# Pair blocks of a recommendation tower: from split fp32r matmuls to paired float32 matmuls on half the rows each

## The chip, the cores and the metric

One core of one Trainium2 chip runs the whole program. The metric is the device time of one execution in microseconds (us). In the profile PE is TensorE, PEld its weight loads, DVE VectorE, ACT ScalarE, POOL GpSimd, and SPq, ACTq, POOLq are the DMA issues of SyncE, ScalarE and GpSimd.

## What is computed

512 samples, 32 embedding tables with rows of 64 floats. For each of the 496 pairs of fields i < j the bilinear form of the two embeddings is taken; with 16 dense features that gives 512 inputs to a small MLP.

```python
e = stack([tbl_f[ids[:, f]] for f in range(32)], axis=1)      # 512 x 32 x 64
p, q = e[:, ids_x, :], e[:, ids_y, :]                         # all pairs i < j, 496 of them
z = einsum('bpj,bpj->bp', einsum('bpi,pij->bpj', p, w), q)    # w: 496 x 64 x 64
h = concatenate([z, dense_ctx], axis=1)                       # 512 x 512
h = maximum(h @ W_top1 + b_top1, 0)                           # 512 -> 512
h = maximum(h @ W_top2 + b_top2, 0)                           # 512 -> 256
y = h @ W_top3
```

## The kernel before

Everything is held transposed: partitions are embedding elements, the free axis is the batch of 512. The fields are taken in 16 pairs m (fields 2m and 2m+1; the code calls this index m).

**Fields.** Eight indirect DMAs (`L413`, GpSimd) per m bring 128 rows of one table each into `gathered` (a ring of four m's). TensorE turns them over by four transposes (`L607`) into a PSUM slot, and ScalarE copies the slot: once whole to `e_pairs[:, m]` (`L441`), and then so that each field stands as high part (fp32r) and low part (the rest) on the two halves of the partitions in `e_parts` (`L442` to `L454`, with the subtraction `L510` on VectorE).

**Weights.** SyncE loads w in groups g of four fields (`L361`), copies part of it to the other half of the partitions (`L368`), and waits before it reuses a buffer. Chunks of four rows are split into `w_high` (ScalarE, `L465`) and `w_low` (VectorE for m below 8, GpSimd from 8 on, `L346`).

**Blocks.** A block (m, i) multiplies field i with the weights of both pairs (i, 2m) and (i, 2m+1): two fp32r matmuls over 128 rows, with w_high and w_low, into one of four PSUM slots (`L631`). There are 240 blocks. VectorE multiplies the slot with `e_pairs[:, m]` into `products`, a ring of 8 (`L538`). The sum over the 64 elements is a matmul of the product with a selector of ones, 32 columns wide, into `z_ps` (`L581`); four products stand in four quadrants of 32 output partitions, and four such sums are issued together (`sum_batch`), four blocks or more after the last product they need (`SUM_LAG`). The 16 pairs (2m, 2m+1) go the same way by matmuls of their own (`L618`, `L529`).

**Slots.** `free_slot` makes the matmul of slot n wait until the reader of slot n - 4 (VectorE's product, or ScalarE's copies of a field) is done.

**Order.** `schedule()` writes one list of steps by a cost model; each engine walks through it in that order. GpSimd's gathers stand in it between its splits.

**Tail.** ScalarE copies `z_ps` to SBUF in four tiles (`L482`), the first MLP layer is 16 float32 matmuls over 128 rows (`L639`), the second 8 (`L643`), then the last product and the store. Three quarters of the first output tile are computed before the last sums.

Of the kernel before, what the change touches and what calls it, by code (L numbers as in the profile page):

```python
# [6 lines left out]
F32R = mybir.dt.float32r  # L31
# [5 lines left out]
P = 128  # L37
FIELDS = 32
# [7 lines left out]
SPLIT_RING = 4  # L46
SLOTS = 4
PRODUCT_RING = 8
GATHER_RING = 4
POOL_SPLITS_FROM = 8  # L50
SUM_LAG = 4

POOL_SPLIT = 1.2
BLOCK = 0.66
DIAGONAL = 0.41
TRANSPOSES = 0.45
VECTOR = 0.58
LANDING = 2.5
FIELDS_SPLIT = 4.0
BLOCKS_LEFT = 3  # L60
LOWS_AFTER = 1
DIAGONALS_AFTER = 0
SPLIT_AHEAD = 3
# [7 lines left out]
def lane_of(i, m):  # L71

    before = sum(2 * (MS - 1 - a // 2) for a in range(i % 4, i, 4))
    return before + 2 * (m - i // 2 - 1)


def chunks_of(m):

    return (2 * m + 3) // 4


def first_chunk(m):
    return sum(chunks_of(a) for a in range(m))


def chunk_list():
    return [(m, c) for m in range(MS) for c in range(chunks_of(m))]


def schedule():  # L90

    chunks = chunk_list()
    gathers = [(m, t, f) for m in range(MS) for t in range(BT) for f in range(2)]
    steps, landed, taken_at = [], {}, {}
    pool = tensor = vector = 0.0
    gathered = split = taken = 0
    lows_due = None  # L110

    def gather_until(limit):

        nonlocal pool, gathered
        while gathered < len(gathers) and gathers[gathered][0] < taken + GATHER_RING and pool < limit:
            steps.append(("gather", *gathers[gathered]))
            if gathers[gathered][0] >= GATHER_RING:
                pool = max(pool, taken_at[gathers[gathered][0] - GATHER_RING])
            pool += 1
            landed[gathers[gathered][0]] = pool + LANDING  # L120
            gathered += 1

    def vector_step():

        nonlocal tensor, vector
        vector = max(vector, tensor) + VECTOR
        tensor = max(tensor, vector - (SLOTS - 1) * VECTOR)

    def split_chunk():
        nonlocal pool, split  # L130
        if split < len(chunks):
            if chunks[split][0] >= POOL_SPLITS_FROM:
                gather_until(tensor)
                pool = max(pool, tensor) + POOL_SPLIT
            else:
                vector_step()
            steps.append(("weights", split))
            split += 1

    def take_fields():  # L140

        nonlocal tensor, taken, lows_due
        gather_until(float("inf") if gathered < 8 * (taken + 1) else tensor)
        tensor = max(tensor, landed[taken])
        steps.append(("fields", taken))
        tensor += TRANSPOSES
        taken_at[taken] = tensor
        taken += 1
        lows_due = LOWS_AFTER

    def make_lows():
        nonlocal lows_due
        if lows_due is not None:
            vector_step()
            steps.append(("lows", taken - 1))
            lows_due = None

    steps.append(("diagonals", 0))
    for _ in range(SPLIT_AHEAD):
        split_chunk()  # L160
    for m in range(MS):
        if taken == m:
            take_fields()
        if taken == m + 1:
            make_lows()
        tensor = max(tensor, taken_at[m] + FIELDS_SPLIT)
        gather_until(tensor)
        steps.append(("diagonal", m))
        tensor += DIAGONAL
        vector_step()  # L170
        for i in range(2 * m):
            steps.append(("block", m, i))
            tensor += BLOCK
            vector_step()
            if m % 2 and i == min(2 * m - 1, DIAGONALS_AFTER) and m // 2 + 1 < GS:
                steps.append(("diagonals", m // 2 + 1))
            if lows_due is not None:
                lows_due -= 1
                if lows_due <= 0:
                    make_lows()  # L180
            if i % 4 == 0:
                split_chunk()
            gather_until(tensor)
            if lows_due is None and taken < MS and (
                    taken == m + 1 and i >= 2 * m - 1 - BLOCKS_LEFT
                    or gathered >= 8 * (taken + 1) and tensor >= landed[taken]):
                take_fields()
    make_lows()
    assert taken == MS and gathered == len(gathers) and split == len(chunks)
    return steps  # L190


def sum_batches():

    return [[(m, i) for i in range(c, min(c + 4, 2 * m))] for m in range(MS) for c in range(0, 2 * m, 4)]


def dlrm_tower(nc, dense_ctx, ids, tables, W_top1, b_top1, W_top2, b_top2, W_top3, w, out):
# [4 lines left out]
    split_at = {}  # L206
    for s in STEPS:
        if s[0] == "fields":
            slot_at["E", s[1]] = len(slot_at)
        elif s[0] == "diagonal":  # L210
            slot_at["D", s[1]] = len(slot_at)
        elif s[0] == "block":
            slot_at[s[1:]] = len(slot_at)
            product_at[s[1:]] = len(product_at)
        elif s[0] in ("weights", "diagonals"):
            split_at[s] = len(split_at)
    by_slot = {n: k for k, n in slot_at.items()}
    chunks = chunk_list()

    def loads_of(g, c):  # L220

        return sum(5 if c < a else 6 for a in range(g % 2, g + 1, 2) if c <= a)

    def by_pool(step):
        return step[0] == "weights" and chunks[step[1]][0] >= POOL_SPLITS_FROM

    low_at = {}
    for s in STEPS:
        if s in split_at:
            low_at[s] = sum(by_pool(a) == by_pool(s) for a in low_at)  # L230

    with ExitStack() as ctx:
# [8 lines left out]

        e_parts = sb("e_parts", [P, FIELDS - 1, BATCH], F32R)
        pair_part = sb("pair_part", [P, BATCH], F32R)
        e_pairs = sb("e_pairs", [P, MS, BATCH])
        raw_rows = [4 * (GS - 1), 4 * GS]
        raw = [sb(f"raw{h}", [P, raw_rows[h], 4, EMBED]) for h in range(2)]
        w_high = sb("w_high", [P, SPLIT_RING, 4, 2 * EMBED], F32R)
        w_low = sb("w_low", [P, SPLIT_RING, 4, 2 * EMBED], F32R)
        d_high = sb("d_high", [P, 2, 2, 2, EMBED], F32R)
        d_low = sb("d_low", [P, 2, 2, 2, EMBED], F32R)  # L250
        products = sb("products", [P, PRODUCT_RING, BATCH])
        d_products = sb("d_products", [P, 2, BATCH])
        selector = sb("selector", [P, 2 * 32])
        identity = sb("identity", [P, P])

        zero_row = products[0:1, PRODUCT_RING - 1, :].bitcast(BF16)[:, 0:BATCH]
        dense_sb = sb("dense_sb", [P, BT, 32])
# [3 lines left out]


        tail = raw[0][:].rearrange("p i j l -> p (i j l)")
        w1_sb = tail[:, 0:4 * N1].rearrange("p (t n) -> p t n", t=4)
        w2_sb = tail[:, 4 * N1:4 * N1 + 4 * N2].rearrange("p (t n) -> p t n", t=4)
        z_sb = tail[:, 3072:3072 + 4 * BATCH].rearrange("p (t b) -> p t b", t=4)
        h1_sb = tail[:, 5120:5120 + 4 * BATCH].rearrange("p (t b) -> p t b", t=4)
# [7 lines left out]
        small_loaded = sem("small_loaded")  # L275
        w1_loaded = sem("w1_loaded")
        raw_loaded = [[sem(f"raw{h}_rows{4 * c}_loaded") for c in range(GS)] for h in range(2)]
# [5 lines left out]
        pair_copied = sem("pair_copied")  # L283
        fields_high = sem("fields_high")
        pair_split = sem("pair_split")
        fields_low = sem("fields_low")
        w_high_ready = sem("w_high_ready")
        w_low_vector = sem("w_low_vector")
        w_low_pool = sem("w_low_pool")
# [5 lines left out]
        z_copied = sem("z_copied")  # L295
# [8 lines left out]
        def tile_summed(t):  # L304

            return 1 + max(q for (m, i), q in product_at.items() if lane_of(i, m) // 32 == t)


        FILLS = len(slot_at)

        def wait_split(engine, *step):

            engine.wait_ge(w_low_pool if by_pool(step) else w_low_vector, low_at[step] + 1)

        def wait_rows_split(engine, g, c):

            if c < chunks_of(2 * g + 1):
                wait_split(engine, "weights", first_chunk(2 * g + 1) + c)
            if c == g:
                wait_split(engine, "diagonals", g)  # L320

        def wait_group_split(engine, g):

            wait_rows_split(engine, g, g)

        def raw_chunk(m, c):

            g = m // 2
            rows = min(4, 2 * m - 4 * c)
            j = 2 * (m % 2)  # L330
            return raw[g % 2][:, 4 * c:4 * c + rows, j:j + 2, :], rows

        def raw_diagonals(g):

            flat = raw[g % 2][:].rearrange("p i j l -> p (i j) l")
            return flat[:, 16 * g + 1:16 * g + 12:10, :]
# [359 lines left out]
```

## Time and profile before

| what | us |
|---|---|
| three runs | 284.9, 288.74, 289.76; median 288.74 |
| the profiled execution, first to last instruction (span) | 287.1 |
| median of the runs less that span | 1.6 |
| TensorE busy, share of the span | 241.4, 84% |
| VectorE busy | 187.8, 65% |
| GpSimd busy | 186.8, 65% |
| ScalarE busy | 98.7, 34% |

The profile is of one execution, whose span is 287.1 us; a time of its own outside the span isn't listed, so the 1.6 us between the span and the median stands for what lies around it. A busy share is an average over the span; the matmul records are pipelined, so that records of neighbouring matmuls overlap, and what one costs is read from start to start.

### The profile page before, as it was taken

What the parts mean: (1) busy time and instruction counts of PE and PEld (TensorE: products, weight loads), DVE (VectorE), ACT (ScalarE), POOL (GpSimd) and SP (SyncE); (2) the same over time, 40 slices, a digit from 0 to 9 for tenths busy, and PEclk for the clock granted to TensorE, in tenths of its full rate; (3) what the DMA queues carried; (4) which work ended last, traced back from release to release, by engine and by line L of the source; (5) the groups of instructions that cost most, each with busy time, mean ns of one, the idle gap of its engine ahead of it and who ended that gap; (6) DMA issues with size and microseconds to landing.
All of it is one profiled execution on the core that took longest, in us unless ns stands there. A gap on an engine that the chain in (4) does not pass through costs nothing.

```text
span 287.1 us, 3671 instructions
## 1 busy us (share of the span) xinstructions
PE 241.4 (84%) x1160; PEld 122.4 (43%) x1160; DVE 187.8 (65%) x305; ACT 98.7 (34%) x175; POOL 186.8 (65%) x181
## 2 busy tenths in 40 slices
PE   5221447597698599999999999999999999999995
PEld 2010324244344354555455445544554555553441
DVE  1131243587799668898788787989888788783021
ACT  2063155155256244416253261633415112200011
POOL 4777777777777788797987969898973533400000
PEclk9999999889999989999999999999999999999999
DMA  4574273127625662277534675200062000000000
GB/s 60 114 154 111 46 170 73 29 53 167 140 62 135 144 150 53 49 162 164 124 65 106 149 165 131 49 20 18 18 170 54 10 2 0 0 2 0 0 0 0
DMA packets 47298, 22.37 MB, mean 78 GB/s; under 512 B 42412, under 2 KB 42928, under 8 KB 47280
## 3 DMA queue, kind: packets, MB, share of 16 engines
q1 hardware_dynamic: 41584, 17.91, 27.5%
q0 software_dynamic: 4096, 4.20, 8.1%
q10 hardware_dynamic: 1600, 0.04, 0.3%
q8 instruction: 9, 0.15, 0.2%
q14 instruction: 9, 0.07, 0.1%
HBM read 14.78 MB, written 0.00 MB: 51 GB/s over the span
## 4 chain that ended last, share of the span: by engine, by line
PE 53%; POOL 30%; issue 9%; DMA 4%; ACT 3%; DVE 1%
PE slots L631 28%; POOL gathered L413 27%; PE z_ps L581 15%; PE slots L639 5%; DMA gathered<-in_tbl,ids_sb 4%; POOL w_low L346 3%; PE z_ps L643 2%; PE slots L607 1%; PE slots L618 1%; DMA ids_sb<-in_ids 1%; ACT w_high L465 0%; ACT e_parts L454 0%; ACT e_parts L452 0%; ACT e_pairs L441 0%; ACT pair_part L442 0%
## 5 line engine op out<-in xcount | busy, mean ns | idle before, releaser
L538 DVE TENSOR_TENSOR products<-slots,e_pairs 128x512 f32<-128x512 f32 x240 | 152.3, 683 | 43.1 <-PE slots L631 41.0
L413 POOL DMA_INDIRECT gathered<-in_tbl,ids_sb x128 | 126.4, 987 | 35.1 <-issue 32.6
L631 PE MATMUL slots<-e_parts,w_high 128*128 128x512 f32 x240 | 103.7, 432 | 0.1
L631 PE MATMUL slots<-e_parts,w_low 128*128 128x512 f32 x240 | 96.2, 401 | 0.0
L346 POOL TENSOR_TENSOR w_low<-raw,w_high 128x512 fp32r<-128x512 f32 (+1 forms) x48 | 59.9, 1250 | 27.5 <-ACT w_high L465 26.9
L631 PEld LDWEIGHTS slots<-e_parts,w_high 128*128 128x128 f32 x240 | 46.8, 195 | 56.0 <-issue 35.2
L465 ACT ACTIVATE w_high<-raw 128x512 fp32r<-128x512 f32 (+1 forms) x64 | 38.1, 603 | 93.0 <-PE slots L631 85.2
L581 PE MATMUL z_ps<-products,selector 128*32 128x512 f32 x480 | 69.7, 620 | 0.0
L631 PEld LDWEIGHTS slots<-e_parts,w_low 128*128 128x128 f32 x240 | 46.5, 194 | 7.5
L607 PE MATMUL slots<-identity,gathered 128*128 128x128 f32 x64 | 16.3, 330 | 28.4 <-DMA gathered<-in_tbl,ids_sb 28.4
L441 ACT ACTIVATE e_pairs<-slots 128x512 f32<-128x512 f32 x16 | 9.6, 598 | 55.3 <-PE slots L607 55.3
L607 PEld LDWEIGHTS slots<-identity,gathered 128*128 128x128 f32 x64 | 9.3, 155 | 37.3 <-DMA gathered<-in_tbl,ids_sb 33.9
L581 PEld LDWEIGHTS z_ps<-products,selector 128*32 128x32 f32 x480 | 10.2, 109 | 24.2 <-issue 17.4
L529 DVE TENSOR_TENSOR d_products<-slots,e_pairs 64x512 f32<-64x512 f32 x16 | 11.1, 694 | 12.7 <-PE slots L618 12.4
L618 PE MATMUL slots<-e_parts,d_high 128*128 128x512 f32 x16 | 8.4, 526 | 10.6 <-ACT e_parts L454 10.6
L510 DVE TENSOR_TENSOR pair_part<-e_pairs,pair_part 128x512 fp32r<-128x512 f32 x16 | 11.5, 721 | 6.0 <-ACT pair_part L442 6.0
L346 DVE TENSOR_TENSOR w_low<-raw,w_high 128x512 fp32r<-128x512 f32 (+1 forms) x16 | 9.8, 617 | 8.0 <-ACT w_high L465 8.0
L639 PE MATMUL slots<-raw 128*128 128x512 f32 x32 | 14.2, 595 | 0.0
L618 PEld LDWEIGHTS slots<-e_parts,d_high 128*128 128x128 f32 x16 | 3.3, 206 | 18.6 <-ACT e_parts L454 14.1
L546 DVE TENSOR_SCALAR raw<-slots,b_sb 128x512 f32<-128x512 f32 x2 | 1.5, 751 | 14.1 <-PE slots L639 14.1
L452 ACT ACTIVATE e_parts<-pair_part 64x512 fp32r<-64x512 f32 x16 | 10.0, 622 | 1.5 <-DVE pair_part L510 1.3
L454 ACT ACTIVATE e_parts<-pair_part 64x512 fp32r<-64x512 f32 x15 | 9.4, 630 | 0.2
(35 smaller groups left out, 86.4 us busy)
## 6 DMA issues: line engine op xcount, KB each, us to landing
raw<-in_L_rec_w SPq DMA_DIRECT2D x112, 64.0 KB, 2.5
raw<-raw SPq DMA_DIRECT2D x28, 256.0 KB, 3.0
gathered<-in_tbl,ids_sb POOLq DMA_INDIRECT x128, 2.6
raw<-in_L_rec_w SPq DMA_DIRECT2D x16, 48.0 KB
raw<-in_L_rec_w SPq DMA_DIRECT2D x16, 32.0 KB
raw<-in_W_top SPq DMA_DIRECT2D x1, 512.0 KB
raw<-in_L_rec_w SPq DMA_DIRECT2D x16, 16.0 KB
raw<-in_W_top SPq DMA_DIRECT2D x16, 2.0 KB
```

Of the source, the lines that this page charges most:

```text
L346: return engine.tensor_tensor(low, src, high, ALU.subtract)
L413: pool.indirect_dma_start(out=gathered[:, m % GATHER_RING, t, f, :], out_offset=None, in_=tables[2 * m + f], in_offset=bass.IndirectOffset ...
L452: last = nc.scalar.activation(e_parts[64:128, 2 * m, :], pair_part[0:64, :], ACT.Copy)
L465: nc.scalar.activation(w_high[:, c % SPLIT_RING, 0:rows, :].rearrange("p i (j l) -> p i j l", j=2), src, ACT.Copy).then_inc(w_high_ready, 1)
L510: nc.vector.tensor_tensor(pair_part[:], e_pairs[:, m, :], pair_part[:].bitcast(F32), ALU.subtract).then_inc(pair_split, 1)
L529: nc.vector.tensor_tensor(d_products[half:half + 64, m // 2 % 2, :], slots[64:128, n % SLOTS, :], e_pairs[64:128, m, :], ALU.mult).then_in ...
L538: nc.vector.tensor_tensor(products[:, q % PRODUCT_RING, :], slots[:, n % SLOTS, :], e_pairs[:, m, :], ALU.mult).then_inc(products_ready, 1)
L581: return nc.tensor.matmul(z_ps[32 * quadrant:32 * quadrant + 32, t, :], selector[:, 31 - r:63 - r], of, start=False, stop=last, skip_group ...
L607: last = nc.tensor.transpose(slots[:, n % SLOTS, P * t:P * t + P], gathered[:, m % GATHER_RING, t, :, :].rearrange("p f k -> p (f k)"), id ...
L618: last = nc.tensor.matmul(slots[:, n % SLOTS, :], weights[:, m // 2 % 2, m % 2, :, :].rearrange("p c l -> p (c l)"), e_parts[:, 2 * m, :], ...
L631: last = nc.tensor.matmul(slots[:, n % SLOTS, :], weights[:, c % SPLIT_RING, i % 4, :], e_parts[:, i, :], start=part == 0, stop=part == 1)
L639: return nc.tensor.matmul(slots[:, (FILLS + n) % SLOTS, :], w1_sb[:, k, P * n:P * n + P], z_sb[:, k, :], start=k == 0, stop=k == 3, skip_g ...
```

## The change

High and low parts go away. A float32 matmul takes the block directly: field i lies on one half of the partitions in `e_pairs` already (even fields on 0 to 63, odd ones on 64 to 127), its weights are loaded to the same half, and the matmul uses 64 rows. Blocks 2a and 2a+1 of one m stand next to each other in the order (a "duo"), one on each half of the rows, in two PSUM slots. All of w stays in SBUF in one tile loaded without waits; the copies between halves, the splits on ScalarE, VectorE and GpSimd and the `e_parts` copies go away (every other m needs one more copy, `e_moved`, for the single pairs). GpSimd only gathers, with a ring of 8. The products' ring is 16, and the sums are issued eight at a time. The PSUM slots stay four. The last sums all come before the first layer, and the copies of `z_ps` are shared by ScalarE and VectorE.

```diff
-SPLIT_RING = 4
 SLOTS = 4
-PRODUCT_RING = 8
-GATHER_RING = 4
+PRODUCT_RING = 16
+GATHER_RING = 8
+DIAGONAL_RING = 4
+SUM_BATCH = 8
 SUM_LAG = 4
...
+FIRST_LANDED = 15.0
+LANDED_EVERY = 10.0
+DUO = 1.37
...
     for m in range(MS):
         if taken == m:
+            count = (made - summed) // 4 * 4
+            if count:
+                steps.append(("sum", summed, count))
+                summed += count
             take_fields()
+        for a in duos(m):
+            steps.append(("duo", m, a))
+            clock += DUO
+            made += 2
+            sum_up_to(made - SUM_LAG)
+            if taken == m + 1 and taken < MS and clock >= FIRST_LANDED + LANDED_EVERY * taken:
+                take_fields()
+        if m % 2:
+            steps.append(("singles", m // 2))
...
+                elif s[0] == "duo":
+                    m, a = s[1:]
+                    pe.wait_ge(weights_loaded[m // 2], 16 * loads_of(m // 2))
+                    pe.wait_ge(fields_ready, a + 1)
+                    for i in (2 * a, 2 * a + 1):
+                        n, half, at = slot_at[i, m], 64 * (i % 2), place(i, 2 * m)
+                        free_slot(n)
+                        nc.tensor.matmul(
                             slots[:, n % SLOTS, :],
+                            weights[half:half + 64, at:at + 2, :].rearrange("k p l -> k (p l)"),
+                            e_pairs[half:half + 64, a, :], start=True, stop=True).then_inc(slot_filled, 1)
...
+                elif s[0] == "sum":
+                    first, count = s[1:]
+                    pe.wait_ge(products_ready, first + count)
+                    for p in range(first, first + count):
+                        q, row = row_at[by_product[p]]
+                        last = sum_over_l(q, row, products[:, p % PRODUCT_RING, :], p + 4 >= len(product_at))
+                    last.then_inc(products_summed, count)
...
+            for m in range(MS):
+                if m >= GATHER_RING:
+
+                    pool.wait_ge(slot_filled, slot_at["E", m - GATHER_RING] + 1)
+                for t in range(BT):
+                    for f in range(2):
+                        pool.indirect_dma_start(
...
+            for t in (0, 2):
+                act.wait_ge(products_summed, len(product_at))
+                nc.scalar.activation(z_sb[:, t, :], z_ps[:, t, :], ACT.Copy).then_inc(z_copied[0], 1)
```

## Rows read from the trace of the kernel before

**Rows 1.** The page, part 1: busy us (share of the span) and instructions.
```profile
PE 241.4 (84%) x1160; PEld 122.4 (43%) x1160; DVE 187.8 (65%) x305; ACT 98.7 (34%) x175; POOL 186.8 (65%) x181
```

**Rows 2.** The page, part 4: the chain that ended last, by line.
```profile
PE slots L631 28%; POOL gathered L413 27%; PE z_ps L581 15%; PE slots L639 5%; DMA gathered<-in_tbl,ids_sb 4%; POOL w_low L346 3%; PE z_ps L643 2%; PE slots L607 1%; PE slots L618 1%; DMA ids_sb<-in_ids 1%; ACT w_high L465 0%; ACT e_parts L454 0%; ACT e_parts L452 0%; ACT e_pairs L441 0%; ACT pair_part L442 0%
```

**Rows 3.** Groups by line and shape: count, busy, mean ns, idle before.
```profile
L538 DVE TENSOR_TENSOR products<-slots,e_pairs 128x512 f32<-128x512 f32 x240 | 152.3, 683 | 43.1 <-PE slots L631 41.0 <-issue 0.7 <-PE z_ps L581 0.7
L413 POOL DMA_INDIRECT gathered<-in_tbl,ids_sb x128 | 126.4, 987 | 35.1 <-issue 32.6 <-DMA ids_sb<-in_ids 1.2 <-PE slots L631 0.6
...
L639 PE MATMUL slots<-raw 128*128 128x512 f32 x32 | 14.2, 595 | 0.0
...
L529 DVE TENSOR_TENSOR d_products<-slots,e_pairs 64x512 f32<-64x512 f32 x16 | 11.1, 694 | 12.7 <-PE slots L618 12.4
```

**Rows 4.** Timeline of PE, 240 to 247 us: start, us, line, op.
```profile
240.31 1.06 PE L581 MATMUL z_ps<-products,selector 128*32 128x512 f32 x8
241.30 0.50 PE L631 MATMUL slots<-e_parts,w_high 128*128 128x512 f32 x1
241.64 0.39 PE L631 MATMUL slots<-e_parts,w_low 128*128 128x512 f32 x1
241.87 0.39 PE L631 MATMUL slots<-e_parts,w_high 128*128 128x512 f32 x1
...
243.03 0.39 PE L631 MATMUL slots<-e_parts,w_low 128*128 128x512 f32 x1
243.35 1.07 PE L581 MATMUL z_ps<-products,selector 128*32 128x512 f32 x8
244.34 0.50 PE L631 MATMUL slots<-e_parts,w_high 128*128 128x512 f32 x1
```

**Rows 5.** Timeline of DVE, the same stretch.
```profile
242.14 2.48 DVE L538 TENSOR_TENSOR products<-slots,e_pairs 128x512 f32<-128x512 f32 x4 [0.36 <-PE slots L631]
```

**Rows 6.** Timeline of all engines, 193 to 202 us: slots held by VectorE.
```profile
197.18 3.66 DVE L538 TENSOR_TENSOR products<-slots,e_pairs 128x512 f32<-128x512 f32 x6
...
197.90 0.19 PEld L631 LDWEIGHTS slots<-e_parts,w_high 128*128 128x128 f32 x1 [0.57 <-DVE products L538]
197.91 0.50 PE L631 MATMUL slots<-e_parts,w_high 128*128 128x512 f32 x1
...
198.24 0.39 PE L631 MATMUL slots<-e_parts,w_low 128*128 128x512 f32 x1
...
198.50 0.66 PE L607 MATMUL slots<-identity,gathered 128*128 128x128 f32 x4
```

**Rows 7.** The chain in order of time: first and last of 72 gathers, its landing.
```profile
3.26 1.09 POOL gathered L413
...
93.95 0.95 POOL gathered L413
95.20 3.40 DMA gathered<-in_tbl,ids_sb
```

**Rows 8.** Timeline of PE, 0 to 67 us.
```profile
40.39 0.63 PE L631 MATMUL slots<-e_parts,w_high 128*128 128x512 f32 x1
40.82 0.63 PE L631 MATMUL slots<-e_parts,w_low 128*128 128x512 f32 x1
...
66.03 0.33 PE L607 MATMUL slots<-identity,gathered 128*128 128x128 f32 x1 [0.59 <-DMA gathered<-in_tbl,ids_sb]
```

**Rows 9.** Timeline of SP, 0 to 30 us: loads of w, issued one after the other.
```profile
1.26 10.54 SPq L361 DMA_DIRECT2D raw<-in_L_rec_w  x16
```

**Rows 10.** Timeline of all engines, 255 to 288 us: the tail.
```profile
264.56 0.59 PE L581 MATMUL z_ps<-d_products,selector 128*32 128x512 f32 x1
...
265.08 11.43 PE L639 MATMUL slots<-raw 128*128 128x512 f32 x26
265.29 0.60 ACT L482 ACTIVATE raw<-z_ps 128x512 f32<-128x512 f32 x1 [11.10 <-PE z_ps L581]
...
276.34 7.03 PE L643 MATMUL z_ps<-raw 128*128 128x512 f32 x16
```

More of the change, by code:

```diff
@@ L30 @@
 F32 = mybir.dt.float32
-F32R = mybir.dt.float32r
 BF16 = mybir.dt.bfloat16
@@ L45 @@
 N1, N2 = 512, 256
-SPLIT_RING = 4
 SLOTS = 4
-PRODUCT_RING = 8
-GATHER_RING = 4
-POOL_SPLITS_FROM = 8
+PRODUCT_RING = 16
+GATHER_RING = 8
+DIAGONAL_RING = 4
+SUM_BATCH = 8
 SUM_LAG = 4
[L53 to L63, printed above, removed]
+FIRST_LANDED = 15.0
+LANDED_EVERY = 10.0
+DUO = 1.37
+TRANSPOSES = 0.6
 def pair(i, j):
     return i * (FIELDS - 1) - i * (i - 1) // 2 + j - i - 1
-def lane_of(i, m):
-    before = sum(2 * (MS - 1 - a // 2) for a in range(i % 4, i, 4))
-    return before + 2 * (m - i // 2 - 1)
@@ L77, in chunks_of @@
[L77 to L87, printed above, removed]
-def schedule():
[L105 to L138, printed above, removed]
@@ new lines, in duos, with quadrant, rows_of_quadrants @@
+def duos(m):
+    swapped = m % 4 in (2, 3)
+    order = []
+    for a in range(0, m - 1, 2):
+        order += [a + 1, a] if swapped else [a, a + 1]
+    return order + [m - 1] * (m % 2)
+def quadrant(i, m):
+    a = i // 2
+    moved = m % 4 == 3 and a == m - 1
+    return i % 2 + 2 * ((a % 2) ^ moved)
+def rows_of_quadrants():
+    at, used = {}, [0] * 4
+    for i in range(FIELDS - 2):
+        for m in range(i // 2 + 1, MS):
+            q = quadrant(i, m)
+            at[i, m] = q, used[q]
+            used[q] += 2
+    assert used == [120] * 4
+    return at
@@ L148, in take_fields, with sum_up_to @@
         taken += 1
[L149 to L160, printed above, removed]
+    def sum_up_to(last):
+        nonlocal summed
+        while last - summed >= SUM_BATCH:
+            steps.append(("sum", summed, SUM_BATCH))
+            summed += SUM_BATCH
@@ L209, in dlrm_tower, with place @@
             slot_at["E", s[1]] = len(slot_at)
[L210 to L216, printed above, removed]
-    by_slot = {n: k for k, n in slot_at.items()}
[L218 to L230, printed above, removed]
+        elif s[0] == "duo":
+            for i in (2 * s[2], 2 * s[2] + 1):
+                slot_at[i, s[1]] = len(slot_at)
+                product_at[i, s[1]] = len(product_at)
+        elif s[0] == "singles":
+            slot_at["D", 2 * s[1]] = len(slot_at)
+            slot_at["D", 2 * s[1] + 1] = len(slot_at)
+    by_slot = {n: k for k, n in slot_at.items()}
+    by_product = {q: k for k, q in product_at.items()}
+    row_at = rows_of_quadrants()
+    FILLS = len(slot_at)
+    base = {}
+    for half in range(2):
+        at = 0
+        for i in range(half, FIELDS - 2, 2):
+            base[i] = at
+            at += FIELDS - 2 * (i // 2 + 1)
+    def place(i, j):
+        return base[i] + j - 2 * (i // 2 + 1)
     with ExitStack() as ctx:
@@ L302, in dlrm_tower, with loads_of, runs_of_w1 @@
         y_stored = sem("y_stored")
[L304 to L336, printed above, removed]
-        W1_LOADS = 2 + MS + sum(
-            1 + (lane_of(i, MS - 1) + 1) // 32 - lane_of(i, i // 2 + 1) // 32 for i in range(FIELDS - 2))
-        def low_part(engine, c):
-            src, rows = raw_chunk(*chunks[c])
-            low, high = (x[:, c % SPLIT_RING, 0:rows, :].rearrange("p i (j l) -> p i j l", j=2)
-                         for x in (w_low, w_high[:].bitcast(F32)))
-            return engine.tensor_tensor(low, src, high, ALU.subtract)
+        def loads_of(g):
+            return 4 * g + 2 + (2 if g else 3)
+        def runs_of_w1():
+            runs = []
+            for i in range(FIELDS - 2):
+                for m in range(i // 2 + 1, MS):
+                    q, r = row_at[i, m]
+                    if runs and m > i // 2 + 1 and runs[-1][1] == q and r % 32:
+                        runs[-1][3] += 2
+                    else:
+                        runs.append([pair(i, 2 * m), q, r, 2])
+            return runs
+        W1_LOADS = 1 + len(runs_of_w1()) + MS + 4
         block = ctx.enter_context(nc.Block())
@@ L352, in _ @@
             sp.dma_start(ids_sb[:], ids.rearrange("(t p) f -> p t f", p=P)).then_inc(ids_loaded, 16)
[L354 to L357 removed]
+            for g in range(GS):
+                for i in range(4 * g + 2):
+                    j = max(4 * g, 2 * (i // 2 + 1))
                     k = 4 * g + 4 - j
[L359 to L362 removed]
@@ L381, in _ @@
-            wait_group_split(sp, GS - 2)
-            sp.dma_start(w2_sb, W_top2.rearrange("(t p) n -> p t n", p=P)).then_inc(w1_loaded, 16)
-            n = 1
-            for i in range(FIELDS - 2):
-                lane, row, left = lane_of(i, i // 2 + 1), pair(i, 2 * (i // 2 + 1)), 2 * (MS - 1 - i // 2)
-                while left:
-                    t, r = lane // 32, lane % 32
-                    k = min(left, 32 - r)
-                    at = 32 * (i % 4) + r
-                    sp.dma_start(w1_sb[at:at + k, t, :], W_top1[row:row + k, :]).then_inc(w1_loaded, 16)
-                    lane, row, left, n = lane + k, row + k, left - k, n + 1
+                    sp.dma_start(weights[64 * (i % 2):64 * (i % 2) + 64, place(i, j):place(i, j) + k, :],
+                                 w[pair(i, j):pair(i, j) + k, :, :].rearrange("p k l -> k p l")
+                                 ).then_inc(weights_loaded[g], 16)
@@ new lines, in _ @@
+                for half in range(2):
+                    i = 4 * g + 2 * half
+                    row = pair(i, i + 1)
+                    if row:
+                        sp.dma_start(single_weights[64 * half:64 * half + 64, g, :, :],
+                                     w[row - 1:row + 1, :, :].rearrange("p k l -> k p l")
+                                     ).then_inc(weights_loaded[g], 16)
+                    else:
+                        for c in range(2):
+                            sp.dma_start(single_weights[0:64, g, c, :], w[0, :, :]).then_inc(weights_loaded[g], 16)
@@ L395, in _ @@
-            sp.dma_start(w1_sb[112:128, 3, :], W_top1[N1 - DENSE:N1, :]).then_inc(w1_loaded, 16)
-            assert n + MS + 1 == W1_LOADS
+                sp.dma_start(w1_sb[at:at + 1, 3, :], W_top1[row:row + 1, :]).then_inc(w1_loaded, 16)
+            for q in range(4):
+                row = N1 - DENSE + 4 * q
+                sp.dma_start(w1_sb[32 * q + 28:32 * q + 32, 3, :], W_top1[row:row + 4, :]).then_inc(w1_loaded, 16)
             sp.wait_ge(y_ready, 1)
```

351 lines of the change are left out of this document (115 added, 236 removed).

## The prediction, made before the changed kernel was run

> **What bounds the kernel now.** I read the busy shares first [rows 1]: TensorE 84%, VectorE and GpSimd 65%. No engine fills the span, so the chain comes next [rows 2]: 27% of the span is gathers in a row on GpSimd, then 28% blocks and 15% sums on TensorE, and 7% the two dense layers. That order is in time. The chain in order of time [rows 7] has 72 gathers back to back from 3.26 to 93.95 us, the last landing at 98.6; from there TensorE sets the end. So there are two stages: one in which fields arrive too slowly, and one in which blocks and sums are worked off.
>
> How fast each stage goes: 71 intervals between 3.26 and 93.95 give 1.277 us per gather, 10.2 us per m (eight gathers). A block costs two fp32r matmuls 0.23 us apart, and four sums in four quadrants together take 0.99 us to the next block's start [rows 4]; the whole turn of four blocks and four sums is 244.34 - 241.30 = 3.04 us, 0.76 us a block. VectorE needs 2.48 us for its four products [rows 5] and waits for TensorE. Early matmuls follow each other at 0.43 us (40.39 to 40.82 us) [rows 8]: 512 columns at the 1.2 GHz level, against 0.23 us at 2.4 GHz later; TensorE had stood idle for some us between fields there.
>
> **The change part by part.**
>
> *Gathers.* Their number and length stay [rows 3], and GpSimd has nothing else to do. The last of 128 is issued at 3.26 + 127 x 1.277 = 165.4 us and field pair 15 lands near 169. Before, the gathers ended at 210 because GpSimd's splits and a ring of four held them back. Whether that matters depends on TensorE's place at that time, below. Field pair 5 stands at 66.0 us in both [rows 8].
>
> *Loads of w.* 16 loads took 10.54 us to issue [rows 9], 0.66 us each. The change issues 145 of them (4g + 2 and 2 or 3 for each of eight groups g), all by 97 us, no wait between. Group 1 (13 loads) is issued by 10 us and needed after 36 us, group 7 by 97 and needed after 200. I cost them at nothing; the cover is tens of us. The small loads of W_top1 behind them, 69 in all, end their issue by 145 us.
>
> *Splits and copies of parts.* They go from ScalarE, VectorE and GpSimd. In the second stage only VectorE's place counts, since TensorE waits for its products.
>
> *Blocks.* A float32 matmul over 512 columns is two records. In the first layer 26 of them stand between 265.08 and 276.34 us [rows 10], 0.433 us each, so a float32 block alone takes 0.86 us against 0.46 now. The bet is that two on different halves of the rows run side by side. This trace has no row halves, but has four column quadrants: eight records of 0.43 us in 0.99 us [rows 4], where one after the other would be 3.4. Bounds for a duo: 0.86 (fully side by side) and 1.72 us (one after the other). I take 0.86, the quadrants' case being nearest.
>
> *Eight sums at once.* Two rounds of four in the quadrants: a round is 0.86; 0.09 us before and 0.13 after it are left of the turn [rows 4] (the sums start 0.09 after the last block's 0.23 is over, and 0.99 - 0.86 = 0.13). So 0.09 + 2 x 0.86 + 0.13 = 1.94 us per eight, where two turns of four cost 2.16.
>
> *If TensorE were never held*, four duos (3.44 and 0.11 for the first weight load, 0.34 against 0.23 in [rows 4]) and eight sums would take 5.5 us for eight products, against 6.07 now.
>
> *But there are four slots, and a turn fills eight.* Follow one turn from its first matmul at 0. All slots are free. Weights 0.11, second record at 0.54, a float32 record lasts 0.60 [rows 3], so both slots are full at 1.14; VectorE starts 0.10 later (second record 241.64 + 0.39 to 242.14 [rows 4, 5]) at 1.24. Products start 0.60 apart and last 0.68: (2.48 - 0.68) / 3 [rows 5]. The eighth matmul (second half of duo 4) needs the slot of the fourth product, which starts at 1.24 + 1.80 = 3.04 and ends at 3.72. TensorE goes on 0.04 us after (197.18 + 0.68 to 197.90) and shows its weight load again, 0.34 instead of 0.23 us to the next record [rows 6]. So this matmul starts at 3.76 and leaves the array at 3.76 + 0.11 + 0.86 = 4.73. Then the sums: 4.73 + 1.94 = 6.67 us. In those 1.94 us VectorE empties its slots (its eighth product ends near 5.7), then stands idle until 1.24 us into the next turn. **A turn of eight costs 6.67 us, 0.83 us a product, against 0.76 before.** VectorE, at 8 x 0.60 = 4.8 us of work, isn't full; it and TensorE wait for each other in turn, because eight sums leave too long a stretch in which nothing is put into four slots.
>
> *The sum.* I make it against the profiled execution (287.1 us). Up to field pair 5, 66.0 + 0.2 us: before it there are only 20 products, and each m's work fits under its 10.2 us of gathers even where a burst begins at the 1.2 GHz level (m = 4: four duos and eight sums are a turn of 6.7, and two slow duos add 2 x 0.86, 8.4 us), so the gathers still set this point. From there the work no longer fits: m = 5 is 5 x 1.67 = 8.3 with its fields and singles, 10.2 in all, and m = 6 is 10.0 and its fields. So TensorE hardly waits for a landing again (pair 15 lands at 169 and is needed after 210). What is left is 220 products = 27.5 turns x 6.67 = 183.4 us. Between them: ten field pairs at 0.6 (four transposes 0.66 [rows 6], partly in a slot wait) = 6; six pairs of single matmuls, 1.3 each (two products of 0.69 on VectorE [rows 3] in the same chain) = 8; two batches of their sums, 1.1 each, = 2. Last sum leaves TensorE at 66.2 + 183.4 + 16 = 265.6.
>
> *The tail* has no part of layer 1 ahead of it any more. Last record's end 0.17 later, copy of z 0.14 after that and 0.60 long, 0.04, then 32 records x 0.433 = 13.9, then from the first record of layer 2 to the end as before, 287.1 - 276.34 = 10.7 [rows 10]: 25.6 us, where before 22.0 followed the sums. End of span 291.2. With the 1.6 us between span and median: **293 us, against 288.7**. Beside it the span before in the same cuts: 66.1, then 199 to 265.1, then 22.0. The stage of blocks is a tie, 199.4 against 199, since the turn's +0.6 us x 27.5 = +16 is paid by what goes: waits for late gathers and for splits, and 16 of the single matmuls' halves. The tail is the loss.
>
> Errors inside this case: fields and singles could cost 4 us less or more, the hand-over on 27 turns 0.1 us each: 288 to 298.
>
> **The rivals.**
>
> *Slots don't hold TensorE (faster).* If the chain over the slots were shorter than I read it, or VectorE were quicker once nothing else runs on it, a turn would approach 5.5 us. Then the gathers bound until field pair 8 (98 us, where 8 products are still unsummed), and 192 products' worth are 24 turns x 5.5 = 132, fields and singles 12: 242, + 25.6 + 1.6 = 269. For it: in the turn of before no slot was ever waited for. Against it: that turn put four into four slots; eight don't go. A shorter chain by half of 1.2 us a turn would give 281.
>
> *Pairs overlap but stretch (slower).* If of each duo the weight loads show (a 128 x 128 load adds 0.11 us where nothing covers it [rows 6], so 0.22 a duo), both the first duo and the last matmul of a turn grow by 0.22: 27.5 x 0.44 = 12 us, 305 us. For it: a duo has four loads of 0.19 us, where the sums' loads are only 32 columns wide. Against it: in the float32 layer the loads vanish behind records of 0.43. The Trainium skill (TensorE: Matmul & The Clock Gate, Part 3, "Measured speedup vs the span model") gives 3.07 times for four row tiles, not four. By that page a duo would stretch to 0.86 x 4 / 3.07 = 1.12 us and the total, an estimate, to about 307; this trace's four quadrants reach 3.4 / 0.99 = 3.5 times, and no row of it shows row tiles.
>
> *No overlap of the halves (much slower).* A duo takes 1.72 us, and a turn 0.11 + 8 x 0.86 + 1.94 = 8.9 us; this decides as soon as the two halves share anything that streams. 27.5 x 8.9 = 245 us, and the early stage loses 5: 66 + 5 + 245 + 16 + 25.6 + 1.6 = 359. Against it: the quadrants do overlap in this trace, and there four streams of 128 rows feed the array, here two of 64.
>
> **How the numbers follow.** My case 0.62 (nine in ten of it inside 288 to 298); free slots or something half way to it 0.18; stretched pairs 0.11; no overlap 0.09. A measurement here tells about 2% from no change, that is 283.0 and 294.5. Faster: the 0.18 and the lower edge, 0.21. My case puts two thirds below 294.5: same 0.42. Slower: the rest of my case, stretched pairs and no overlap, 0.37. The range leaves no overlap out at the top and the last of the free-slot case at the bottom: 273 to 306; the likeliest case alone is 288 to 298.
>
> **What would show it.** In the profile after: pairs of float32 records on the two halves that start within 0.1 us (or 0.43 apart) in place of one after the other; turns of eight sums every 6.7 us (5.5: free slots; 8.9: no overlap); the third and fourth duo of a turn starting after a wait for VectorE's products, their two halves about 0.6 us apart; VectorE idle once a turn for about 2.3 us with TensorE's slots as releaser; gathers over by about 166 us and no wait of the transposes for them after 78 us; first record of layer 1 near 266.5. If TensorE waits for landings after 100 us, or turns are of another length, my sum is wrong at that term.

## The result, and the profile after

The changed kernel takes 293.35 us (median of 4 runs, 293.31 to 293.38), the kernel before 287.44 us beside it: ratio 1.025, interval 1.018 to 1.033. So it is slower, and since the interval lies across 2%, whether by more or by less than that is open. The profiled execution spans 291.6 us; forecast were 291.2 for the span and 293 for the time.

Busy shares and the chain by line, of the kernel after:

```profile
PE 251.1 (86%) x1184; PEld 93.4 (32%) x1184; DVE 163.3 (56%) x267; ACT 19.0 (7%) x31; POOL 121.4 (42%) x133
...
PE slots L425 44%; PE z_ps L397 18%; POOL gathered L281 15%; PE slots L453 5%; PE slots L435 2%; PE z_ps L457 2%; PE slots L407 2%; DVE d_products L358 1%; DMA gathered<-in_tbl,ids_sb 1%; DMA ids_sb<-in_ids 1%; DVE e_pairs L372 0%; ACT z_sb L318 0%; PE z_ps L478 0%; ACT e_pairs L328 0%; DVEq L357 0%
```

Against [rows 1, 2]: ScalarE falls from 98.7 to 19.0 us and GpSimd from 186.8 to 121.4, as the splits and copies are gone, and gathers are 15% of the chain where they were 27%; the time doesn't fall all the same. TensorE is busier by 10 us, and the chain runs over it for longer. Blocks (`L425`) and sums (`L397`) are 62% of the chain.

One turn of the late stage, timeline of all engines of the kernel after (start, us, engine, line, operation, in brackets the idle time ahead and what ended it):

```profile
217.96 0.30 PEld L425 LDWEIGHTS slots<-e_pairs,weights 64*128 64x128 f32 x4 [0.84 <-issue]
217.96 4.92 PE L425 MATMUL slots<-e_pairs,weights 64*128 64x512 f32 x16
...
219.22 4.88 DVE L349 TENSOR_TENSOR products<-slots,e_pairs 128x512 f32<-128x512 f32 x8 [1.81 <-PE slots L425]
220.03 0.29 PEld L425 LDWEIGHTS slots<-e_pairs,weights 64*128 64x128 f32 x2 [0.91 <-issue]
220.56 0.29 PEld L425 LDWEIGHTS slots<-e_pairs,weights 64*128 64x128 f32 x2 [0.24 <-DVE products L349]
221.22 0.29 PEld L425 LDWEIGHTS slots<-e_pairs,weights 64*128 64x128 f32 x2 [0.37 <-issue]
221.76 0.29 PEld L425 LDWEIGHTS slots<-e_pairs,weights 64*128 64x128 f32 x2 [0.24 <-DVE products L349]
222.81 0.16 PEld L397 LDWEIGHTS z_ps<-products,selector 128*32 128x32 f32 x8 [0.76 <-DVE products L349]
222.81 1.92 PE L397 MATMUL z_ps<-products,selector 128*32 128x512 f32 x16
...
224.67 0.30 PEld L425 LDWEIGHTS slots<-e_pairs,weights 64*128 64x128 f32 x4 [0.84 <-issue]
```

Read this turn by the weight loads, since the matmul records melt into one busy piece of 4.92 us. From 217.96 to 224.67 us are 6.71 us for eight blocks and eight sums (before: 6.08 for two turns of [rows 4]). The first two duos load their weights together. Then the loads come singly, at 220.03, 220.56, 221.22 and 221.76, one matmul each: these four wait for VectorE, which started its first product at 219.22, 1.26 us into the turn. Two of the four rows name it. The other two say "issue", but VectorE's first four products, 0.60 us apart and 0.68 long, end at 219.9, 220.5, 221.1 and 221.7, and each of the four loads starts 0.05 or 0.12 us behind one of these ends. The sums start only when the last of these has streamed. VectorE is idle for 1.8 us a turn. TensorE reads as 98% busy here all the same (6.60 of 6.71 us), because a slow stagger of overlapping records leaves no gap.

The two ends of the blocks' stage and the tail, timeline of PE of the kernel after:

```profile
64.69 0.33 PE L407 MATMUL slots<-identity,gathered 128*128 128x128 f32 x1 [1.16 <-DMA gathered<-in_tbl,ids_sb]
...
74.86 0.33 PE L407 MATMUL slots<-identity,gathered 128*128 128x128 f32 x1 [0.19 <-DMA gathered<-in_tbl,ids_sb]
...
263.44 1.07 PE L397 MATMUL z_ps<-d_products,selector 128*32 128x512 f32 x8 [1.53 <-DVE d_products L358]
264.33 1.90 PE L397 MATMUL z_ps<-products,selector 128*32 128x512 f32 x16
...
267.03 13.97 PE L453 MATMUL slots<-z_sb,w_sb 128*128 128x512 f32 x32 [0.81 <-ACT z_sb L318]
...
280.84 7.03 PE L457 MATMUL z_ps<-h_sb,w_sb 128*128 128x512 f32 x16
```

The last wait of a transpose for a gather is 0.19 us, at 74.86. Pair 5 stands at 64.7 us (66.0 before), the last sums end at 266.2, the tail takes 25.4 us (22.0 before). TensorE waits twice at the end, 1.53 us for the last single products and 0.81 for the copy of z.

### The profile page after: what moved, and what is told of

It is laid out like the page before. It is cut to its first block, busy times and chain, and to the rows that moved or that the text cites. A ratio compares the mean times of both kernels' runs of the same rounds, so it can differ in the third digit from the quotient of the medians.

```text
span 291.6 us, 3434 instructions
## 1 busy us (share of the span) xinstructions
PE 251.1 (86%) x1184; PEld 93.4 (32%) x1184; DVE 163.3 (56%) x267; ACT 19.0 (7%) x31; POOL 121.4 (42%) x133
## 4 chain that ended last, share of the span: by engine, by line
PE 74%; POOL 15%; issue 6%; DVE 2%; DMA 2%; ACT 0%; DVEq 0%
PE slots L425 44%; PE z_ps L397 18%; POOL gathered L281 15%; PE slots L453 5%; PE slots L435 2%; PE z_ps L457 2%; PE slots L407 2%; DVE d_products L358 1%; DMA gathered<-in_tbl,ids_sb 1%; DMA ids_sb<-in_ids 1%; DVE e_pairs L372 0%; ACT z_sb L318 0%; PE z_ps L478 0%; ACT e_pairs L328 0%; DVEq L357 0%
## 5 line engine op out<-in xcount | busy, mean ns | idle before, releaser
L349 DVE TENSOR_TENSOR products<-slots,e_pairs 128x512 f32<-128x512 f32 x240 | 147.6, 683 | 100.1 <-PE slots L425 88.8
L425 PE MATMUL slots<-e_pairs,weights 64*128 64x512 f32 x480 | 146.2, 636 | 2.2 <-DVE d_products L358 0.2
L281 POOL DMA_INDIRECT gathered<-in_tbl,ids_sb x128 | 121.0, 945 | 40.1 <-issue 38.1
L425 PEld LDWEIGHTS slots<-e_pairs,weights 64*128 64x128 f32 x480 | 57.5, 188 | 80.5 <-issue 66.3
L397 PE MATMUL z_ps<-products,selector 128*32 128x512 f32 x480 | 57.9, 598 | 1.5 <-DVE products L349 1.3
L397 PEld LDWEIGHTS z_ps<-products,selector 128*32 128x32 f32 x480 | 12.5, 109 | 42.7 <-DVE products L349 22.5
L453 PE MATMUL slots<-z_sb,w_sb 128*128 128x512 f32 x32 | 14.0, 594 | 0.8 <-ACT z_sb L318 0.8
L435 PE MATMUL slots<-e_moved,single_weights 64*128 64x512 f32 x16 | 9.7, 686 | 0.0
L435 PE MATMUL slots<-e_pairs,single_weights 64*128 64x512 f32 x16 | 9.5, 677 | 0.1
L453 PEld LDWEIGHTS slots<-z_sb,w_sb 128*128 128x128 f32 x32 | 6.0, 190 | 8.9 <-issue 8.9
L457 PE MATMUL z_ps<-h_sb,w_sb 128*128 128x512 f32 x16 | 7.0, 592 | 0.0
L397 PE MATMUL z_ps<-d_products,selector 128*32 128x512 f32 x16 | 2.1, 605 | 2.5 <-DVE d_products L358 2.5
```

The source lines that it names most:

```text
L281: pool.indirect_dma_start(out=gathered[:, m % GATHER_RING, t, f, :], out_offset=None, in_=tables[2 * m + f], in_offset=bass.IndirectOffset ...
L349: nc.vector.tensor_tensor(products[:, q % PRODUCT_RING, :], slots[:, n % SLOTS, :], e_pairs[:, m, :], ALU.mult).then_inc(products_ready, 1)
L397: return nc.tensor.matmul(z_ps[32 * q:32 * q + 32, t, :], selector[:, 31 - r:63 - r], of, start=False, stop=last, skip_group_check=True)
L425: nc.tensor.matmul(slots[:, n % SLOTS, :], weights[half:half + 64, at:at + 2, :].rearrange("k p l -> k (p l)"), e_pairs[half:half + 64, a, ...
L435: nc.tensor.matmul(slots[:, n % SLOTS, :], single_weights[64 * half:64 * half + 64, g, :, :].rearrange("k p l -> k (p l)"), field, start=T ...
L453: return nc.tensor.matmul(slots[:, (FILLS + n) % SLOTS, :], w1_sb[:, k, P * n:P * n + P], z_sb[:, k, :], start=k == 0, stop=k == 3, skip_g ...
```

## The experiments

My theory: four slots against eight blocks in a row hold the duos; the row halves do overlap; gathers set the start. The rivals: TensorE is simply full, the overlap is not a matter of row halves, the gathers cost only the first landing. Every time below is to be read against 293.35 us; one without a range is of a single execution. The kernels with half the products, one half of the rows or half the gathers leave part of the work out or do it on other data, so their times are for the argument alone.

### Sums by four

```diff
-SUM_BATCH = 8
+SUM_BATCH = 4
```

> The changed kernel with the sums issued four at a time instead of eight; all else the same. Theory (four slots hold the duos): a turn is now two duos and four sums, which need only the four slots there are: 0.11 + 4 x 0.43 + 0.09 + 0.86 + 0.13 = 2.91 us for four products, 5.8 for eight instead of 6.7. The gathers then set the pace up to field pair 8, so not all of it is seen: time 278 us (273 to 283), ratio about 0.97 to the kernel before. Rival (TensorE is simply full, as its busy share of 99% in the late stretches says): every extra batch of sums adds its own 0.22 us of switching, eight products cost 6.9, time about 299 us.

Measured: 278.93 us (278.72 to 279.08, 4 runs), ratio to the kernel before 0.966 (0.960 to 0.971). Timeline of this kernel:

```profile
215.17 1.99 PE L425 MATMUL slots<-e_pairs,weights 64*128 64x512 f32 x8
216.43 2.48 DVE L349 TENSOR_TENSOR products<-slots,e_pairs 128x512 f32<-128x512 f32 x4 [0.45 <-PE slots L425]
217.09 0.16 PEld L397 LDWEIGHTS z_ps<-products,selector 128*32 128x32 f32 x8 [0.76 <-issue]
217.09 1.07 PE L397 MATMUL z_ps<-products,selector 128*32 128x512 f32 x8
218.08 0.30 PEld L425 LDWEIGHTS slots<-e_pairs,weights 64*128 64x128 f32 x4 [0.84 <-issue]
```

A turn of four takes 218.08 - 215.17 = 2.91 us, the sum of its parts, and VectorE's four products run on beneath the sums. More mode changes, less time: "TensorE is full" is out. One number of the change, eight for four, costs 14.4 us, and with four in its place the rest of the change is a gain of 3.4%. The gathers, which I had holding this kernel up to field pair 8, did so only up to pair 5: its transposes wait for a landing for the last time at 64.9 us.

### Shorter products on VectorE

```diff
-nc.vector.tensor_tensor(products[:, q % PRODUCT_RING, :], slots[:, n % SLOTS, :],
-                        e_pairs[:, m, :], ALU.mult).then_inc(products_ready, 1)
+nc.vector.tensor_tensor(products[:, q % PRODUCT_RING, 0:256], slots[:, n % SLOTS, 0:256],
+                        e_pairs[:, m, 0:256], ALU.mult).then_inc(products_ready, 1)
```

VectorE also sets `products` to zero once at the start.

> The changed kernel with VectorE's products on 256 of the 512 columns (the other half of each product stays zero, so half of the samples get no pair terms); TensorE's work is the same. Theory (four slots hold the duos): products start about 0.33 us apart and last 0.41, the eighth matmul of a turn is free to start at 1.24 + 0.99 + 0.41 + 0.04 = 2.68 us, where the array itself gets to it at 2.69, so the turn falls from 6.7 to about 5.5 us and the time to 273 us (268 to 278). Rival (TensorE is full): no change, 293 us.

Measured: 274.3 us. Timeline of this kernel:

```profile
228.18 4.05 PE L428 MATMUL slots<-e_pairs,weights 64*128 64x512 f32 x16
...
229.44 1.61 DVE L352 TENSOR_TENSOR products<-slots,e_pairs 128x256 f32<-128x256 f32 x4 [2.42 <-PE slots L428]
...
234.02 0.70 PE L428 MATMUL slots<-e_pairs,weights 64*128 64x512 f32 x2
```

The same matmuls in the same order, and 19 us less: TensorE was waiting for VectorE. The turn is 5.84 us, not 5.5. The products do start 0.34 us apart, but only two by two, as narrow stretches of VectorE's timeline (229.4 to 229.9 and 230.5 to 230.75 us) show:

```profile
229.44 0.76 DVE L352 TENSOR_TENSOR products<-slots,e_pairs 128x256 f32<-128x256 f32 x2 [2.42 <-PE slots L428]
230.30 0.76 DVE L352 TENSOR_TENSOR products<-slots,e_pairs 128x256 f32<-128x256 f32 x2
```

The third product comes 0.86 us after the first, a duo's time: it has to wait until the second duo has filled its slots, which I had left out. With that the same chain gives 1.26 + 0.86 + 0.34 + 0.41 + 0.05 + 0.11 + 0.86 + 1.94 = 5.83. So even here the slots still hold.

The same cut in the sums-by-four kernel:

> Sums by four and VectorE's products on 256 of 512 columns (the other half of the samples gets no pair terms). Theory: with sums by four the slots and VectorE no longer hold TensorE in the late stage, so a quicker VectorE brings only what is left around field pairs and singles: turn unchanged at 2.92 us, time 276.5 us (274 to 279) against 278.9. Rival (VectorE still sets part of every turn): 270 us or less, as the eight-sum kernel gained 19.

Measured: 274.94 us, inside the theory's range and far from the rival's 270. Timeline of PE of this kernel:

```profile
214.03 1.99 PE L428 MATMUL slots<-e_pairs,weights 64*128 64x512 f32 x8
215.95 1.07 PE L400 MATMUL z_ps<-products,selector 128*32 128x512 f32 x8
216.95 1.99 PE L428 MATMUL slots<-e_pairs,weights 64*128 64x512 f32 x8
```

The turn stays at 2.92 us, as the theory has it; the 4.0 us less than with whole products (2.4 forecast) came off elsewhere in the same stage. The time is also near the eight-sum kernel's 274.3: with VectorE quick, the batch size hardly matters. That is the slot theory from its other side.

### Both blocks of a duo on one half of the rows

```diff
-n, half, at = slot_at[i, m], 64 * (i % 2), place(i, 2 * m)
+n, half, at = slot_at[i, m], 0, place(i, 2 * m)
```

> The changed kernel with both blocks of a duo taken on rows 0 to 63 (odd fields' blocks are computed from the even field and its weights instead, so the pair terms of odd fields are replaced). Number, size and order of all instructions stay. Theory (the two halves of the rows are what lets two matmuls run side by side): a duo costs 4 x 0.43 = 1.72 us instead of 0.86, a turn 0.11 + 6.88 + 1.94 = 8.9 us, time 355 us (345 to 365). Rival (two float32 matmuls on 64 rows overlap because they go to different slots, wherever their rows are): no change, 293 us.

Measured: 356.4 us. Timeline of PE of this kernel:

```profile
238.42 7.13 PE L425 MATMUL slots<-e_pairs,weights 64*128 64x512 f32 x16
245.48 1.92 PE L397 MATMUL z_ps<-products,selector 128*32 128x512 f32 x16
247.33 7.13 PE L425 MATMUL slots<-e_pairs,weights 64*128 64x512 f32 x16
```

A turn of 8.91 us, with nothing changed but the rows and the data on them: 16 records one after the other at 0.43, and eight sums. That is the plain sum of its parts, so with duos this slow the eight sums at once don't hold TensorE. The overlap is the row halves', and it is worth 63 us. This was my "no overlap" rival made real (359 us forecast for it).

### Half the gathers

```diff
-                for t in range(BT):
+                for t in range(BT // 2):
                     for f in range(2):
                         pool.indirect_dma_start(
...
-pe.wait_ge(fields_gathered[m % GATHER_RING][t], 16 * 2 * (m // GATHER_RING + 1))
+pe.wait_ge(fields_gathered[m % GATHER_RING][t % 2], 16 * 2 * (m // GATHER_RING + 1))
...
-gathered[:, m % GATHER_RING, t, :, :].rearrange("p f k -> p (f k)"), identity[:])
+gathered[:, m % GATHER_RING, t % 2, :, :].rearrange("p f k -> p (f k)"), identity[:])
```

> The changed kernel with 64 gathers instead of 128: samples 256 to 511 take the embeddings of samples 0 to 255, whose gathers are left out. Theory (gathers set the pace until field pair 5, and only until there): a field pair now lands every 5 us, TensorE is in its own pace from pair 1 or 2 on, and the start of that stage moves from 65 to about 16 us while 20 more products and four more field pairs fall into it: time 268 us (263 to 274). Rival (the gathers cost only until the first pair has landed, the rest is TensorE's pace all along): 288 us, 5 us for the first pair's earlier landing.

Measured: 269.3 us. The transposes wait for a landing for the last time at 19.6 us. The start was the gathers', 24 us of it. In the sums-by-four kernel:

> Sums by four with 64 gathers instead of 128 (samples 256 to 511 take the embeddings of samples 0 to 255). Theory: with the faster turn the gathers hold the start longer (to field pair 7 or 8); with half of them TensorE is in its own pace from pair 2 on: 252 us (248 to 256), 27 us below the sums-by-four kernel where the eight-sum kernel gained 24. Rival (TensorE's pace is all that counts already): 270 us or more.

Measured: 253.0 us, 25.9 less, where the eight-sum kernel gained 24.0. With the faster late stage the gathers hold a little more of the time.

### The ring of gathers back at four

```diff
-GATHER_RING = 8
+GATHER_RING = 4
```

> The changed kernel with the gather ring back at four field pairs. Theory: the gathers set the pace only up to pair 5, when TensorE has taken pair m before GpSimd wants its buffer for m + 4, so the ring is worth nothing: 293.3 us (292.8 to 294). Rival (the ring of eight is what keeps late transposes from waiting): over 296 us, with waits of the transposes for gathers after 100 us.

Measured: 295.1 us, which neither side had. No transpose waited for a gather after one at 75.0 us, and at 213 us the kernel was 0.13 us behind the changed one. The rest went near the end; stretches 262 to 266 and 266 to 270 us of this kernel (PE, PEld, DVE, ACT, POOL busy, then the granted clock):

```profile
262.00:266.00 4.00, 2.48 (x13) 0.59 (x16) 1.45 (x3) 0.00 (x0) 0.00 (x0) 0.68 0.00 0
266.00:270.00 4.00, 3.18 (x19) 0.99 (x12) 1.29 (x2) 1.08 (x2) 0.00 (x0) 0.90 0.00 0
```

In stretches of 1 us the clock reads 1.00 from 262 to 263, 0.70 in the next, then 0.50 up to 266 (the 1.2 GHz level), 0.59, and 1.00 again from 267. The sums there, in the timeline of PE:

```profile
263.57 1.93 PE L397 MATMUL z_ps<-d_products,selector 128*32 128x512 f32 x8 [1.52 <-DVE d_products L358]
265.28 2.66 PE L397 MATMUL z_ps<-products,selector 128*32 128x512 f32 x16
```

The same two groups take 1.07 and 1.90 us in the changed kernel. So these 1.6 us are the clock's.

> The same kernel as the gather ring of four once more, with repeats. Its first execution took 295.1 us and not 293.3; its trace shows the start only 0.14 us late and 1.6 us lost between 262 and 270 us, where the granted clock reads 0.68 right behind TensorE's wait of 1.5 us for the last single products. Theory (the ring is worth nothing; the 1.7 us are a drop of the clock behind that wait, which some executions have): the repeats give 293.3 us at the least and up to 295.2, and any above 294 shows a granted clock below 1 there. Rival (the ring costs 1.7 us by itself): all executions within 0.2 us of 295.1, and transposes later than in the changed kernel.

Measured: 293.13, 293.25, 295.03 and 295.71 us, with mean granted clocks of 0.982, 0.982, 0.977 and 0.971 over the span. Two executions are the changed kernel's time to 0.2 us, so the ring by itself is worth nothing. The two long ones have the lower mean clocks, but where in them it fell is open. The longest is 0.5 us beyond what I had allowed. Three of five executions with the ring of four were long and none of four with the ring of eight; whether the smaller ring makes a long one likelier, these few don't show.

### The last sums of single pairs behind the last eight sums

```diff
-return steps
+last = ("sum_diagonals", GS - 4)
+steps.remove(last)
+return steps + [last]
```

> The changed kernel with its last eight sums ahead of the last sums of single pairs, so that TensorE sums while VectorE makes the last two single products. Theory (the 1.53 us in which TensorE waits for them in the changed kernel are on the chain): the eight sums (1.9 us) cover that wait whole, 291.8 us (291.5 to 292.1). Rival (the chain goes over VectorE's products at the end, whatever the order): no change, 293.3 us.

Measured: 290.94 us (290.70 to 291.21, 10 runs), 2.4 less and not 1.5. Timeline of PE of this kernel:

```profile
260.72 1.12 PE L437 MATMUL slots<-e_moved,single_weights 64*128 64x512 f32 x2
261.92 1.92 PE L399 MATMUL z_ps<-products,selector 128*32 128x512 f32 x16
263.66 1.04 PE L399 MATMUL z_ps<-d_products,selector 128*32 128x512 f32 x8
264.65 13.98 PE L455 MATMUL slots<-z_sb,w_sb 128*128 128x512 f32 x32
```

Both waits of the tail are gone, 1.53 and 0.81 us. I had priced only the first; the copy of z that layer 1 starts with needs the block sums alone, and now runs beneath the sums of the singles, as the timeline of ACT shows:

```profile
263.91 1.08 ACT L320 ACTIVATE z_sb<-z_ps 128x512 f32<-128x512 f32 x2 [49.02 <-PE z_ps L399]
```

### Sums by four and a rearranged tail

Last single pair and its sums ahead of the last blocks, three z tiles copied early by ScalarE, and, as in the kernel before, part of layer 1 ahead of the last sums:

```diff
-SUM_BATCH = 8
+SUM_BATCH = 4
...
 for n in range(N1 // P):
     free_slot(FILLS + n)
...
+    for k in range(3):
+        if n == 0:
+            pe.wait_ge(z_copied[0], k + 1)
+        dense_1(n, k)
+    if n == 0:
+        first, count = STEPS[-1][1:]
+        pe.wait_ge(products_ready, first + count)
+        for p in range(first, first + count):
+            q, row = row_at[by_product[p]]
+            last = sum_over_l(q, row, products[:, p % PRODUCT_RING, :], True)
+        last.then_inc(products_summed, count)
...
```

> Sums by four, and the end rearranged: the last single pair and the sums of singles go ahead of the last blocks, ScalarE copies three of the four z tiles as soon as their own last sum is done, and one output tile of layer 1 is computed from them ahead of the last four sums, the other three right behind them. In the sums-by-four kernel the first record of layer 2 comes 20.3 us after the last duo's end (246.2 to 266.6 us). Theory (what stands between is waits and a copy that layer 1 can cover): behind the last duo come 1.1 (sums), 2.6 (three quarters of a tile), 1.1 (last sums), 13 matmuls of 0.86, so 16.0, while 2.1 us of singles and their sums move ahead of it: 2.3 us less, 276.6 us (275 to 278). Rival (the copies of z by ScalarE alone come too late, or the added changes between sums and matmuls eat the gain): 279 us or more.

Measured: 277.27 us (277.05 to 277.34, 4 runs), ratio to the kernel before 0.964 (0.957 to 0.972), 1.7 us below sums by four alone. Timeline of PE of this kernel:

```profile
246.87 1.99 PE L432 MATMUL slots<-e_pairs,weights 64*128 64x512 f32 x8
...
249.78 2.84 PE L460 MATMUL slots<-z_sb,w_sb 128*128 128x512 f32 x6
252.55 1.07 PE L404 MATMUL z_ps<-products,selector 128*32 128x512 f32 x8
253.55 11.43 PE L460 MATMUL slots<-z_sb,w_sb 128*128 128x512 f32 x26
264.81 7.03 PE L464 MATMUL z_ps<-h_sb,w_sb 128*128 128x512 f32 x16
```

The last duo's end, counted as before the run (0.11 + 4 x 0.43 = 1.83 us after its start), is at 248.70, and from there to layer 2 are 16.1 us, as worked out. Of the missing 0.6 us 0.4 are in what moved ahead: it put the last duo off by 2.5 us, not 2.1. This is the fastest version here that computes the whole result, and it beats both kernels.

## Why the prediction was right

**The turn.** Forecast 6.67 us, measured 6.71. Its parts hold too: VectorE starts 1.26 us into the turn (1.24), the last matmul starts at 3.80 (3.76). Two details were off. The waiting halves follow each other by 0.53, 0.66 and 0.54 us, where I had 0.60 throughout: the first half of each duo starts 0.12 us after the product that frees its slot, the second 0.05. The end is set by the fourth product, so it costs nothing. And VectorE's eighth product was put at 5.7 us into the turn, with 2.3 us idle behind it. By my own figures it is 1.24 + 7 x 0.60 + 0.68 = 6.12, which leaves 1.8, and the trace has 6.14 and 1.81. The slip is on the side of the loop that doesn't set the end. Sums by four and the shortened products showed the cause, the same-half run the overlap.

**The overlap.** A duo at 0.86 us was the likeliest of two bounds, and it is what the trace has: two duos and their weight load fill 1.92 us up to the sums (215.17 to 217.09 us, sums by four). The rival of stretched pairs, 305 us, is out. The Trainium skill (TensorE: Matmul & The Clock Gate, Part 3, "Measured speedup vs the span model") has four row tiles at 3.07 times; two halves in float32 here lose nothing, and the estimate from that figure, 307 us, was not borne out.

**The start.** Pair 5 was put at 66.2 us and stands at 65.0, since a gather now comes every 1.25 us and not every 1.277 (162.0 - 3.2 over 127). The forecast took the pace of before. That this point was the gathers' to set, the half-gather run showed.

**Between turns.** From 65.0 to 266.2 are 201.2 us; less 27.5 x 6.71 = 184.5, every turn taken as long as the one shown, leaves 16.7 for field pairs and singles, where I had 16. **The tail** was 25.6 and is 25.4. So the span missed by +0.4 us in sum with -1.2 at the start, +1.1 in the turns, +0.7 between them and -0.2 in the tail: the close hit on the total is partly these cancelling.

**The clock at the start.** I put the 0.43 us between early matmuls, at 40 us before the change, down to the 1.2 GHz level. The trace's granted clock reads 1.00 there; it reads 0.50 from 56 to 58 us, where a block's record (0.63 us, at 56.28) is as long as the one at 40.39. So the level at 40 us was inferred from the pace and not read. It enters only the check that the early work fits under the gathers.

**Gain and loss.** A tie in the blocks' stage and a loss in the tail came out as 201.2 against 199.0 and 25.4 against 22.0, less 1.1 at the start: +4.5 us of span.

**The verdict.** My heaviest single chance, 0.42, was on a change of under 2% and 0.37 on slower. It is slower by 2.5%. The time was met; the kernel before ran at 287.4 instead of 288.7 us beside it, and a forecast of +1.5% left the two cases on one edge.

The free-slot rival (269 us) put 24 us on what the slots hold. Of that sums by four gave back 14.4 and shortened products 19.1.

## What to carry to other kernels

When producer and consumer share a ring, follow one turn of the producer with the ring's size in hand: a batch of other work in between is harmless while what precedes it fits into the ring; beyond that it matters how fast the consumer frees the ring. Here the fast pair of matmuls and the larger batch of sums, each sound alone (the pair with sums by four, the batch on one half of the rows, both turns the plain sum of their parts), together overran four slots. And a busy share of 98% of an engine whose records overlap doesn't say that it sets the pace; shorten its consumer's work and look.

The slots can't simply be made more: `z_ps` and the slots fill four banks each. That those are all eight of PSUM is what the Trainium skill (PSUM — Partial Sum Buffer, Terms) states; no run here tried more slots.

## What the runs showed of the hardware

- **Two float32 matmuls on different row halves cost one.** Two duos take 1.92 us up to the sums, 0.86 a duo, where on the same half 16 records follow each other at 0.43, 1.72 a duo.
- **Behind a wait of 1.5 us the clock fell in one execution and not in others.** The ring-of-four kernel's first trace has the granted clock at 0.50 from 264 to 266 us, right behind TensorE's wait for the last single products, and 1.6 us longer sums; the changed kernel has the same wait, reads 1.00, and its four executions lie within 0.1 us. With the wait gone, ten executions stayed within 0.5 us of each other. That the wait brings the fall is argued, not shown.
- **Gathers became shorter.** 0.945 us each against 0.987 [rows 3]. Before, the long ones coincide with VectorE's subtractions from SBUF to SBUF in the rows I looked at; that those are the cause was not tried.
- **VectorE's products start before the one ahead has ended.** With the slots full, 512 columns start 0.60 us apart and last 0.68, 256 columns start 0.34 apart and last 0.42.
